# Mask products over 64 rows in the upper and lower half of the array, first norm's deviations for four tiles at once

## The chip, the cores and the metric

The kernel runs on one core of a Trainium2 chip. The metric is the device time of one execution in microseconds (us), the median of several runs. The core has five engines with instruction queues of their own, which wait for each other by semaphores: PE (TensorE, matrix products), DVE (VectorE), ACT (ScalarE), POOL (GpSimd) and SP (SyncE, which here only issues DMAs). Each engine works its instructions off in the order in which they are written.

## The reference

Two layers over x of shape 4 x 1024 x 128. The change touches only the first.

```python
x  = L0_attn_x                                   # (4, 1024, 128)
xn = _layernorm(x)                               # (x - m) / sqrt(v + 1e-5)
s  = windowed_attention(xn)                      # 16 heads of 8, rotary, query sees the 64 keys before it and itself
g  = silu(xn @ w_ternary.T * alpha + bias)
x  = x + s * g
xn = _layernorm(x)
s  = chebyshev_linear_attention(xn)              # causal prefix sums, order 6
g  = silu(_layernorm(moe_top2_of_8(xn) + xn) * ln_w + ln_b)
x  = x + s * g
```

The softmax takes the maximum of the masked scores: `scores = where(mask, scores, -1e30)`.

## The kernel before

The first layer is a pipeline over 32 tiles of 128 rows. Each engine has a function `step(head)` that is called for head = 0, 1, 2, ...; a "step h" below is that call on all engines. In one step different tiles stand at different stages: `head` itself is normalised, n = head - 1 is projected and rotated, l1 = head - 2 has its masked maxima taken, l2 = head - 3 its exponentials and weighted values, l3 = head - 4 its gate, l4 and l5 = head - 6 and head - 5 the second norm. Nothing reorders: what an engine does is the order of the lines in its `step`.

Names and lines that matter here:

- PE, `window(n, j)`, j = 0 to 3: starts the sum of one half of a tile's scores in bank `m_ps[j % 2]` with the additive mask, as a product of the identity `eyeb_sb` (128 rows, bf16) and `winm_sb` (128 rows by 512 columns; rows 64 to 127 repeat rows 0 to 63) in L858. For the first four tiles and j < 2 a second product (L860) hides the missing predecessor. `max_scores(n, j)` (L872) adds the scores by products over 32 rows. A step has two pairs of windows: windows 0 and 1, then `offsets(l2, 0)` (L886), which waits for `mm_sb`, then `max_scores` 0 and 1; later windows 2 and 3, `offsets(l2, 2)`, `max_scores` 2 and 3.
- DVE: `maxima` (L1191) four times a step; the scaling of `xn1` (L1201), which waits for POOL's `rstd1`; `bn_stats` and `bn_aggr` of tile head (L1209, L1213); rotation (L1232 to L1237); `xs` low parts (L1255, L1256); gate (L1259, L1265, L1267); L1278, the two copies that write `mm_sb`; L1283, which normalises tile head into `xn`; then L1288 and L1292.
- POOL: L507 to L512 (storing `xn1`), L518, `send(first)` (L499, indirect DMAs that scatter rows), L523 and L525 (doubling `xs`), L530 and L532 (add and power -0.5, which make `rstd` of tile head), L536 (storing `xn1t`), L541 (low part of the experts' weights), `send(second)`, L546 and L548 (`rstd1` of the second norm). The table `SENDS` gives 18 to 24 and 26 to 32 as the steps that scatter; all but two of them send two rows of indices ahead of L523 and one after L541.
- ACT: copies out of PSUM, exponentials (L608), at the end of a step `qt` and `kt` (L665, L667), then `yts` (L671), and at the start of the next the gate's tanh (L614).
- After steps 15, 23, 29 and 33 DVE runs `choose`, the routing of a group of tiles, and PE after steps 16, 24 and 30 its `count`.

SP meanwhile fills two buffers in HBM with zeros until about 170 us. The second layer and the experts follow from about 345 us and are the same in both kernels.

```python
            for n in range(NT + 2):
                if n == min(SENDS):
                    pool.wait_ge(s_zeroed, 16 * BLOCKS)
                step(Tile(0, n), *SENDS.get(n, (0, 0)))
```

Of the kernel before, what the change touches and what calls it, by code (L numbers as in the profile page):

```python
# [9 lines left out]
ALU = mybir.AluOpType  # L10
# [125 lines left out]
def program(nc, x, proj_w, ffn_w, alpha, bias0, out_w, rope, eye, win_max, win_exp, pair_sel,  # L136
            router_w, router_b, cheb_w, cheb_out_w, tri, descend, earlier, slot_tab, experts_w, b1, b2, ln_w, ln_b, out):
    ctx = ExitStack()
    with ctx:
# [27 lines left out]
        winm_sb = sb("winm_sb", [P, NG, P], BF16)  # L167
        hide_sb = sb("hide_sb", [P, NG, W], BF16)
# [17 lines left out]
        mv = sb("mv", [P, 4, 2])  # L186
        rstd = sb("rstd", [P, 4, 2])
# [156 lines left out]
        stats_ready = stage("stats_ready", 2)  # L344
# [10 lines left out]
        rstd_ready = stage("rstd_ready", 2)  # L355
# [124 lines left out]
        def _(pool):  # L480
# [3 lines left out]
            pool.dma_start(winm_sb[:, :, :], win_max).then_inc(s_masks, 16)  # L484
            pool.dma_start(pair_sb[:, :, :], pair_sel).then_inc(s_masks, 16)
# [5 lines left out]
            def send(rows):  # L491

                for i in range(sent[0], sent[0] + rows):
                    n, k = i // 2, i % 2
                    for g in range(len(GROUPS)):
                        if i == 2 * GROUPS[g][0]:
                            pool.wait_ge(s_slots, g + 1)
                    pool.wait_ge(xn1_stored.sem, 4 * (n + 1))
                    nc.gpsimd.indirect_dma_start(xbuf, bass.IndirectOffsetOnAxis(ap=slots[:, k, n:n + 1], axis=0), x16[:, n, :], None).then_inc(s_scattered, 16)  # L499
                sent[0] += rows  # L500

            def step(head, first=0, second=0):
# [23 lines left out]
                if head.exists:  # L526

                    stats_ready.wait(pool, head)
                    turn(pool, s_turn_pool)
                    nc.gpsimd.tensor_scalar(rstd[:, head.batch, 0:1], mv[:, head.batch, 1:2], EPS0, None, ALU.add).then_inc(rstd_ready.sem, 1)  # L530
                    rstd_ready.wait(pool, head, 1)
                    nc.gpsimd.tensor_tensor(rstd[:, head.batch, 1:2], rstd[:, head.batch, 0:1], half_sb[:, 0:1], ALU.pow).then_inc(rstd_ready.sem, 1)  # L532
# [40 lines left out]

            for n in range(NT + 2):
                if n == min(SENDS):
                    pool.wait_ge(s_zeroed, 16 * BLOCKS)
                step(Tile(0, n), *SENDS.get(n, (0, 0)))
# [22 lines left out]
        def _(act):  # L600
            def step(head):
# [224 lines left out]
        def _(pe):  # L826
# [9 lines left out]
            def count(g, read=NT - 1):  # L836
# [4 lines left out]
                pe.wait_ge(s_masks, 16 * 9)  # L841
# [10 lines left out]
            def window(n, j):  # L852
# [5 lines left out]
                nc.tensor.matmul(ps[:, :, :], eyeb_sb[:, :], winm_sb[:, :, :], start=True, stop=True)  # L858
# [71 lines left out]
            def step(head):  # L930
# [63 lines left out]
                if n.exists:  # L994
# [4 lines left out]
                    if n.static and n.index == 0:  # L999
                        pe.wait_ge(s_masks, 16 * 9)  # L1000
# [158 lines left out]
        def _(dve):  # L1159
# [33 lines left out]

            def step(head, placed=None):
# [10 lines left out]
                if head.exists:  # L1205
                    if head.static and head.batch == 0 and head.tau < 2:
                        dve.wait_ge(s_x[head.tau], 16)
                    turn(dve, s_turn_dve)
                    nc.vector.bn_stats(stats[:, head.batch, :], x_all[:, head.index, :]).then_inc(stats_ready.sem, 1)  # L1209
                    stats_ready.wait(dve, head, 1)  # L1210
                    rstd_ready.wait(dve, head.before(4), 1)
                    turn(dve, s_turn_dve)
                    nc.vector.bn_aggr(mv[:, head.batch, :], stats[:, head.batch, :]).then_inc(stats_ready.sem, 1)  # L1213
# [57 lines left out]
                if l1.exists:  # L1271
                    max_transposed.wait(dve, l1)
                    scored.wait(dve, l1.before(4))
                    if l1.static:
                        dve.wait_ge(s_masks, 16 * 9)
# [4 lines left out]
                if head.exists:  # L1280
# [81 lines left out]
            for n in range(8):  # L1362
                step(Tile(0, n))
            dve.wait_ge(s_x[2], 16 * (TAUS - 2))
            for n in range(8, 16):
# [169 lines left out]
def constants():  # L1535
# [19 lines left out]
    return {"rope": np.ascontiguousarray(rope), "eye": np.eye(P, dtype=f), "win_max": win_max.astype(f),  # L1555
# [53 lines left out]
```

## Time and profile before

| | us |
|---|---|
| median of 3 runs (729.42 to 731.31) | 729.83 |
| the profiled execution's own time | 731.82 |
| its span, first to last instruction | 730.0 |
| mean granted share of TensorE's clock | 0.901 |
| PE busy | 580.6 |
| DVE busy | 592.1 |
| ACT busy | 477.8 |
| POOL busy | 400.6 |

PE's busy time overlaps itself, since products are pipelined. The first layer takes the span from about 14 us to 345 us, in steps of some 9.5 us.

### The profile page before, as it was taken

What the parts mean: (1) busy time and instruction counts of PE and PEld (TensorE: products, weight loads), DVE (VectorE), ACT (ScalarE), POOL (GpSimd) and SP (SyncE); (2) the same over time, 40 slices, a digit from 0 to 9 for tenths busy, and PEclk for the clock granted to TensorE, in tenths of its full rate; (3) what the DMA queues carried; (4) which work ended last, traced back from release to release, by engine and by line L of the source; (5) the groups of instructions that cost most, each with busy time, mean ns of one, the idle gap of its engine ahead of it and who ended that gap; (6) DMA issues with size and microseconds to landing.
All of it is one profiled execution on the core that took longest, in us unless ns stands there. A gap on an engine that the chain in (4) does not pass through costs nothing.

```text
span 730.0 us, 21026 instructions
## 1 busy us (share of the span) xinstructions
PE 580.6 (80%) x7083; PEld 384.6 (53%) x7083; DVE 592.1 (81%) x1563; ACT 477.8 (65%) x1179; POOL 400.6 (55%) x625
## 2 busy tenths in 40 slices
PE   1799999988999799888535899999999998688521
PEld 0366666655666466566412466666666665353200
DVE  4588999997999789978459898888888888996396
ACT  0367777755677567556223899999999996345363
POOL 3124554442888558666870455555555553777882
PEclk9999999998999999999555899999999999679555
DMA  9999999980000000000022033333333331212141
GB/s 206 345 288 288 279 284 284 287 240 3 25 21 25 13 11 22 22 20 21 30 79 69 30 118 116 117 117 117 117 117 117 116 103 45 57 51 54 40 113 47
DMA packets 126505, 81.25 MB, mean 111 GB/s; under 512 B 10937, under 2 KB 117313, under 8 KB 126401
## 3 DMA queue, kind: packets, MB, share of 16 engines
q1 hardware_dynamic: 121264, 70.89, 32.3%
q0 software_dynamic: 5136, 9.02, 4.6%
q8 instruction: 59, 0.97, 0.5%
q14 instruction: 46, 0.37, 0.2%
HBM read 18.85 MB, written 49.55 MB: 94 GB/s over the span
## 4 chain that ended last, share of the span: by engine, by line
PE 26%; DVE 23%; ACT 19%; issue 17%; POOL 12%; DMA 2%; SPq 1%; DVEq 0%; ACTq 0%; POOLq 0%
POOL experts_sb L562 9%; PE m_ps L1077 4%; ACT rot L725 4%; DVE mneg L1191 3%; ACT pexp L727 3%; ACT vd L727 3%; PE p_ps L1031 3%; ACT vd L649 2%; PE m_ps L858 2%; PE e_ps L1089 2%; PE yq_ps L1002 2%; DVE rot L1232 2%; DVE rot L1235 2%; DVE early L1218 2%; DVE rot L1237 2%
## 5 line engine op out<-in xcount | busy, mean ns | idle before, releaser
L1191 DVE TENSOR_REDUCE mneg<-m_ps 128x4 bf16<-128x512 f32 x128 | 84.7, 682 | 19.4 <-PE m_ps L872 19.1
L608 ACT ACTIVATE pexp<-e_ps 128x512 f32<-128x512 f32 x128 | 73.2, 601 | 34.7 <-PE e_ps L905 32.3
L562 POOL DMA_INDIRECT experts_sb<-ybuf,slots x64 | 64.2, 1003 | 28.3 <-issue 19.0
L1077 PE MATMUL m_ps<-xs,wb 128*128 128x512 f16 x276 | 75.1, 382 | 3.7 <-ACT xs L735 3.7
L499 POOL DMA_INDIRECT xbuf<-x,slots x64 | 65.6, 1024 | 15.5 <-issue 12.0
L1040 PE MATMUL yq_ps<-kv,tri_sb 128*128 128x360 f32 x128 | 50.9, 526 | 9.3 <-DVE pr L1437 6.2
L922 PE MATMUL yq_ps<-pexp,vd 128*32 128x128 f32 x512 | 51.4, 293 | 2.7 <-ACT pexp L608 1.7
L556 POOL TENSOR_TENSOR pexp<-rot,pexp 128x512 f16<-128x512 f32 x24 | 27.3, 1155 | 47.4 <-DVE kv L1412 45.6
L886 PE MATMUL e_ps<-early 128*128 128x256 bf16 x256 | 51.2, 281 | 2.0 <-DVE early L1278 2.0
L507 POOL COPY xn_all<-early 128x128 f32<-128x128 f32 x32 | 13.0, 406 | 72.2 <-DVE early L1201 68.0
L1438 DVE TENSOR_REDUCE yts<-pr 128x144 f32<-128x720 f32 x32 | 44.8, 1399 | 1.1
L902 PE MATMUL e_ps<-qt,early 32*64 32x128 f16 x512 | 44.9, 223 | 0.0
L641 ACT CAST xs<-rot 128x256 f16<-128x256 f32 x32 | 13.0, 405 | 46.5 <-DVE rot L1237 46.5
L556 POOL TENSOR_TENSOR pexp<-qt,pexp 128x512 f16<-128x512 f32 x24 | 27.9, 1160 | 25.8 <-ACT pexp L727 17.2
L858 PE MATMUL m_ps<-winm_sb,eyeb_sb 128*128 128x512 bf16 x128 | 41.6, 404 | 0.0
L523 POOL COPY xs<-xs 128x128 f16<-128x128 f16 x32 | 10.4, 324 | 55.2 <-ACT xs L641 55.1
L905 PE MATMUL e_ps<-qt,early 32*64 32x64 f16 x512 | 40.3, 191 | 0.0
L1040 PEld LDWEIGHTS yq_ps<-kv,tri_sb 128*128 128x128 f32 x128 | 26.2, 212 | 25.3 <-issue 11.9
L725 ACT ACTIVATE qt<-m_ps,b1b 128x512 f32<-128x512 f32 x46 | 31.6, 687 | 12.0 <-PE m_ps L1077 9.1
L556 POOL TENSOR_TENSOR vd<-rot,vd 128x512 f16<-128x512 f32 x22 | 25.0, 1155 | 25.7 <-DVE kv L1412 25.7
L1089 PEld LDWEIGHTS e_ps<-wb,pexp 128*128 128x128 f16 x576 | 35.1, 98 | 6.8 <-POOL pexp L556 0.3
L956 PE MATMUL p_ps<-early 128*128 128x512 f32 x64 | 37.9, 675 | 0.8 <-ACT early L620 0.4
(221 smaller groups left out, 1959.4 us busy)
## 6 DMA issues: line engine op xcount, KB each, us to landing
xbuf<-zero_sb SPq DMA_DIRECT2D x71, 256.0 KB, 4.0
ybuf<-zero_sb SPq DMA_DIRECT2D x71, 256.0 KB, 4.0
wb<-experts_sb SPq DMA_DIRECT2D x46, 256.0 KB, 2.3
xs<-xbuf SPq DMA_DIRECT2D x23, 256.0 KB, 2.7
ybuf<-vd SPq DMA_DIRECT2D x23, 256.0 KB, 2.2
experts_sb<-in_experts_w SPq DMA_DIRECT2D x8, 512.0 KB, 7.5
x_all<-in_x SPq DMA_DIRECT2D x8, 256.0 KB, 4.9
xbuf<-x,slots POOLq DMA_INDIRECT x64, 2.4
```

Of the source, the lines that this page charges most:

```text
L499: nc.gpsimd.indirect_dma_start(xbuf, bass.IndirectOffsetOnAxis(ap=slots[:, k, n:n + 1], axis=0), x16[:, n, :], None).then_inc(s_scattered, 16)
L556: nc.gpsimd.tensor_tensor(hid[i % 2][:, 1, f, :], gel[f], hid[i % 2][:, 0, f, :], ALU.subtract).then_inc(s_low, 1)
L562: nc.gpsimd.indirect_dma_start(yg[:, n, k, b * C:b * C + C], None, ybuf, bass.IndirectOffsetOnAxis(ap=slots[:, k, B * n + b:B * n + b + 1] ...
L608: nc.scalar.activation(pexp[:, j, :, :], e_ps[j % 2][:, :, :], ACT.Exp, scale=float(D) ** -0.5).then_inc(exp_ready.sem, 1)
L725: nc.scalar.activation(gel[f], u_ps[f % 2], ACT.Gelu, bias=b1b[:, i % 2, f:f + 1]).then_inc(s_gelu, 1)
L858: nc.tensor.matmul(ps[:, :, :], eyeb_sb[:, :], winm_sb[:, :, :], start=True, stop=True)
L886: nc.tensor.matmul(ps[:, i, :], pair_sb[:, jp * NG + 2 * gg + i, :], mm_sb[:, n.batch, :], start=i == 0, stop=True, skip_group_check=True)
L922: nc.tensor.matmul(o, v[:, 1, :], w[:, 0:P], start=True, stop=True, skip_group_check=True)
L1040: last = nc.tensor.matmul(cc_ps[:, a, :, :], tri_sb[:, :], keys[:, :, HALF * a:HALF * a + HALF], start=True, stop=True)
L1077: last = nc.tensor.matmul(u_ps[f % 2], wb1[:, i % 2, f, a, :], xg16[:, i % 2, b, :], start=k == 0, stop=k == len(PARTS) - 1)
L1089: last = nc.tensor.matmul(d_ps[i % 2][:, b, :], hid[i % 2][:, x, f, b * P:b * P + P], wb2[:, i % 2, f, w, :], start=f == 0 and k == 0, sto ...
L1191: nc.vector.tensor_reduce(mneg[:, n.batch, j // 2, (j % 2) * NG:(j % 2) * NG + NG], m_ps[j % 2][:, :, :], AX.X, ALU.max, negate=True).then ...
```

## The change

The mask products contract over 64 rows: `twin_sb` holds two identities of 64 one above the other and side by side, and window j uses the rows 0 to 63 or 64 to 127 of `twin_sb` and `winm_sb`, by the parity of j. One more constant is loaded by a DMA of POOL.

The first norm is rearranged. DVE takes the statistics of tile head + 4 where it took those of head, and those of tiles 0 to 3 ahead of the first step. POOL makes the deviations of four tiles at once, in four operations of four columns (`first_deviations`): once ahead of the first step, and then in every fourth step, where L530 and L532 stood. ACT applies them, as an Identity with scale and bias, between the copies `kt` and `yts`; L1283 on DVE is gone.

```diff
+        twin_sb = sb("twin_sb", [P, P], BF16)
...
-        mv = sb("mv", [P, 4, 2])
-        rstd = sb("rstd", [P, 4, 2])
+        mv0 = sb("mv0", [P, 8, 2])
+        rstd0 = sb("rstd0", [P, 3, 8])
...
+            pool.dma_start(twin_sb[:, :], twin).then_inc(s_masks, 16)
...
+            def first_deviations(k):
+
+                if k >= TAUS:
+                    return
+                at = slice(4 * (k % 2), 4 * (k % 2) + 4)
+                pool.wait_ge(s_mv0, 4 * (k + 1))
+                if k > 1:
+                    xn_ready.wait(pool, Tile(k - 2, 3))
+                nc.gpsimd.tensor_scalar(rstd0[:, 0, at], mv0[:, at, 1], EPS0, None, ALU.add).then_inc(s_rstd0, 1)
+                pool.wait_ge(s_rstd0, 4 * k + 1)
+                nc.gpsimd.tensor_tensor(rstd0[:, 1, at], rstd0[:, 0, at], half_sb[:, 0:1].to_broadcast([P, 4]), ALU.pow).then_inc(s_rstd0, 1)
+                pool.wait_ge(s_rstd0, 4 * k + 2)
+                nc.gpsimd.tensor_tensor(rstd0[:, 0, at], mv0[:, at, 0], rstd0[:, 1, at], ALU.mult).then_inc(s_rstd0, 1)
+                pool.wait_ge(s_rstd0, 4 * k + 3)
+                nc.gpsimd.tensor_scalar(rstd0[:, 2, at], rstd0[:, 0, at], -1.0, None, ALU.mult).then_inc(s_rstd0, 1)
...
-                if head.exists:
-
-                    stats_ready.wait(pool, head)
-                    turn(pool, s_turn_pool)
-                    nc.gpsimd.tensor_scalar(rstd[:, head.batch, 0:1], mv[:, head.batch, 1:2], EPS0, None, ALU.add).then_inc(rstd_ready.sem, 1)
-                    rstd_ready.wait(pool, head, 1)
-                    nc.gpsimd.tensor_tensor(rstd[:, head.batch, 1:2], rstd[:, head.batch, 0:1], half_sb[:, 0:1], ALU.pow).then_inc(rstd_ready.sem, 1)
+                if head.exists and head.batch == 3:
+                    first_deviations(head.tau + 1)
...
+            first_deviations(0)
...
+                if head.exists:
+                    act.wait_ge(s_rstd0, 4 * (head.tau + 1))
+                    xn_transposed.wait(act, head.before(4))
+                    k = head.index % 8
+                    nc.scalar.activation(xn[:, head.batch, :], x_all[:, head.index, :], ACT.Identity, scale=rstd0[:, 1, k:k + 1],
+                                         bias=rstd0[:, 2, k:k + 1]).then_inc(xn_ready.sem, 1)
...
-                nc.tensor.matmul(ps[:, :, :], eyeb_sb[:, :], winm_sb[:, :, :], start=True, stop=True)
+                r = W * (j % 2)
+                nc.tensor.matmul(ps[:, :, :], twin_sb[r:r + W, :], winm_sb[r:r + W, :, :], start=True, stop=True)
...
+            def first_stats(t):
+
+                if t >= NT:
+                    return
+                if t % 4 == 0:
+                    dve.wait_ge(s_x[min(t // 4, 2)], 16 if t < 8 else 16 * (TAUS - 2))
+                    if t >= 8:
+                        dve.wait_ge(s_rstd0, 4 * (t // 4 - 1))
+                turn(dve, s_turn_dve)
+                nc.vector.bn_stats(stats[:, t % 4, :], x_all[:, t, :]).then_inc(s_stats0, 1)
+                dve.wait_ge(s_stats0, t + 1)
+                turn(dve, s_turn_dve)
+                nc.vector.bn_aggr(mv0[:, t % 8, :], stats[:, t % 4, :]).then_inc(s_mv0, 1)
...
+                first_stats(head.index + 4)
...
-                if head.exists:
-                    rstd_ready.wait(dve, head)
-                    xn_transposed.wait(dve, head.before(4))
-                    nc.vector.tensor_scalar(xn[:, head.batch, :], x_all[:, head.index, :], mv[:, head.batch, 0:1], rstd[:, head.batch, 1:2],
-                                            ALU.subtract, ALU.mult).then_inc(xn_ready.sem, 1)
...
+            for t in range(4):
+                first_stats(t)
```

POOL at the start of the program, before and then now (constants' DMAs, the deviations, the first copy of values; in brackets what an instruction waits for):

```order
L488 DMA early<-in_win_exp 64x256 x4
L530 ISA [waits stats_ready]
L530 TENSOR_SCALAR rstd<-mv 128x1
L532 TENSOR_TENSOR rstd<-rstd,half_sb 128x1 [waits rstd_ready]
L518 COPY vd<-vd 128x256
```

```order
L491 DMA early<-in_win_exp 64x256 x4
L513 ISA
L513 TENSOR_SCALAR rstd0<-mv0 128x4 [waits s_mv0]
L515 TENSOR_TENSOR rstd0<-rstd0,half_sb 128x4 [waits s_rstd0]
L517 TENSOR_TENSOR rstd0<-mv0,rstd0 128x4 [waits s_rstd0]
L519 TENSOR_SCALAR rstd0<-rstd0 128x4 [waits s_rstd0]
L537 COPY vd<-vd 128x256
```

Two operations of one column have become four operations of four columns, and they wait for the statistics of four tiles.

POOL in a step that does not scatter, before and then now, from the doubling of `xs` to the deviations of the second norm:

```order
L523 COPY xs<-xs 128x16x8
L525 COPY xs<-xs 128x16x8
L530 TENSOR_SCALAR rstd<-mv 128x1
L532 TENSOR_TENSOR rstd<-rstd,half_sb 128x1
L536 COPY xn1t_all<-early 128x128
L541 TENSOR_TENSOR split_sb<-experts_sb,split_sb 128x2x128
L546 TENSOR_SCALAR rstd1<-mv1 128x1
L548 TENSOR_TENSOR rstd1<-rstd1,half_sb 128x1
```

```order
L542 COPY xs<-xs 128x16x8
L544 COPY xs<-xs 128x16x8
L550 COPY xn1t_all<-early 128x128
L555 TENSOR_TENSOR split_sb<-experts_sb,split_sb 128x2x128
L560 TENSOR_SCALAR rstd1<-mv1 128x1
L562 TENSOR_TENSOR rstd1<-rstd1,half_sb 128x1
```

The copy L536 and the subtraction L541 (now L550 and L555) follow the doubling at once; in every fourth step the four operations L513 to L519 stand between L544 and L550 instead.

ACT at the end of a step and the start of the next, before and then now (`kt`, the new `xn`, `yts`, the gate's tanh, an exponential):

```order
L667 COPY early1<-yq_ps 128x4x128
L671 COPY yts<-yq_ps 128x256
L614 ACTIVATE ez<-early1 128x128
L608 ACTIVATE pexp<-e_ps0 128x512
```

```order
L682 COPY early1<-yq_ps 128x4x128
L687 ACTIVATE early<-x_all,rstd0 128x128
L692 COPY yts<-yq_ps 128x256
L629 ACTIVATE ez<-early1 128x128
L623 ACTIVATE pexp<-e_ps0 128x512
```

The normalised tile (L687) now stands ahead of the copy of `yts`.

## Rows read from the trace of the kernel before

**Rows 1.** Page, costliest groups: count, then busy us, mean ns of one.

```profile
L858 PE MATMUL m_ps<-winm_sb,eyeb_sb 128*128 128x512 bf16 x128 | 41.6, 404 | 0.0
```

**Rows 2.** Waits, 100 to 340 us: who waited for whom; total us, times, longest us.

```profile
DVE mneg L1191 <- PE m_ps L872: 13.8, 20, 2.3
...
PEld e_ps L886 <- DVE early L1278: 7.4, 18, 0.7
```

**Rows 3.** Timeline, end of step 20: start us, us, what, [idle before, releaser].

```profile
207.36 0.60 DVE L1278 COPY early<-t_ps 8x256 bf16<-8x256 bf16 x2
207.47 0.61 PE L858 MATMUL m_ps<-winm_sb,eyeb_sb 128*128 128x512 bf16 x2
...
207.99 0.35 DVE L1283 TENSOR_SCALAR early<-x_all,mv,rstd 128x128 f32<-128x128 f32 x1
208.01 0.11 PEld L886 LDWEIGHTS e_ps<-early 128*128 128x128 bf16 x2 [0.42 <-DVE early L1278]
...
208.34 0.43 PE L872 MATMUL m_ps<-early,qt 32*64 32x128 f16 x16
...
208.79 1.29 DVE L1191 TENSOR_REDUCE mneg<-m_ps 128x4 bf16<-128x512 f32 x2 [0.29 <-PE m_ps L872]
```

**Rows 4.** Timeline, step 13, which does not scatter.

```profile
130.33 0.22 POOL L530 TENSOR_SCALAR rstd<-mv 128x1 f32<-128x1 f32 x1
...
130.61 0.28 DVE L1256 TENSOR_TENSOR xs<-rot,xs 128x128 f16<-128x128 f32 x1
130.64 0.68 POOL L532 TENSOR_TENSOR rstd<-rstd,half_sb 128x1 f32<-128x1 f32 x1
...
131.52 0.67 POOL L541 TENSOR_TENSOR split_sb<-experts_sb,split_sb 128x256 f16<-128x256 f32 x1
...
131.95 0.39 DVE L1267 TENSOR_TENSOR x_all<-x_all,sg 128x128 f32<-128x128 f32 x1
```

**Rows 5.** Timeline, step 32, which has no tile left for L530 and L532.

```profile
332.60 0.71 POOL L541 TENSOR_TENSOR split_sb<-experts_sb,split_sb 128x256 f16<-128x256 f32 x1
332.70 0.75 DVE L1256 TENSOR_TENSOR xs<-rot,xs 128x128 f16<-128x128 f32 x1
...
334.49 0.29 DVE L1267 TENSOR_TENSOR x_all<-x_all,sg 128x128 f32<-128x128 f32 x1
```

**Rows 6.** Timeline, POOL's end of step 19, which scatters, and DVE after it.

```profile
199.70 0.57 POOL L548 TENSOR_TENSOR rstd<-rstd,half_sb 128x1 f32<-128x1 f32 x1
...
200.43 0.28 DVE L1201 TENSOR_SCALAR early<-early,rstd 128x128 f32<-128x128 f32 x1
```

**Rows 7.** Groups by shape, POOL, 660 to 730 us: power and add of four columns.

```profile
L572 POOL TENSOR_TENSOR logits<-logits,half_sb 128x4 f32<-128x4 f32 x3 | 4.4, 1482 | 0.2
L570 POOL TENSOR_TENSOR logits<-logits 128x4 f32<-128x4 f32 x3 | 1.8, 590 | 4.9 <-DVE logits L1472 4.9
```

**Rows 8.** Groups, ACT, 660 to 730 us: Identity with scale and bias from SBUF.

```profile
L764 ACT ACTIVATE xs<-xn_all,logits 128x128 f32<-128x128 f32 x32 | 13.0, 480 | 4.7 <-DVE logits L1479 4.6
```

**Rows 9.** Timeline, ACT at the start of step 14.

```profile
134.49 0.60 ACT L608 ACTIVATE pexp<-e_ps 128x512 f32<-128x512 f32 x1 [0.86 <-PE e_ps L905]
```

**Rows 10.** Timeline, the first tile's norm.

```profile
13.91 0.29 DVE L1209 BATCH_NORM_STATS2 stats<-x_all 128x6 f32<-128x128 f32 x1
...
14.35 0.18 DVE L1213 BATCH_NORM_AGGREGATE mv<-stats 128x2 f32<-128x6 f32 x1
...
14.81 0.24 POOL L530 TENSOR_SCALAR rstd<-mv 128x1 f32<-128x1 f32 x1 [8.57 <-DVE mv L1213]
...
15.77 0.40 DVE L1283 TENSOR_SCALAR early<-x_all,mv,rstd 128x128 f32<-128x128 f32 x1 [1.24 <-POOL rstd L532]
```

**Rows 11.** Timeline after `choose` and `count`: DVE waits for PE; a slow mask pair.

```profile
167.42 0.69 DVE L1191 TENSOR_REDUCE mneg<-m_ps 128x4 bf16<-128x512 f32 x1 [2.24 <-PE m_ps L872]
...
178.21 1.03 PE L858 MATMUL m_ps<-winm_sb,eyeb_sb 128*128 128x512 bf16 x2
```

**Rows 12.** Windows: length, then busy us (instructions) of PE, PEld, DVE, ACT, POOL, granted clock, DMA.

```profile
178.00:188.00 10.00, 9.62 (x156) 6.26 (x155) 7.85 (x27) 6.14 (x18) 5.43 (x11) 0.91 0.05 17
```

More of the change, by code:

```diff
@@ L133, in turn, with program @@
     engine.sem_inc(sem, 1)
-def program(nc, x, proj_w, ffn_w, alpha, bias0, out_w, rope, eye, win_max, win_exp, pair_sel,
+def program(nc, x, proj_w, ffn_w, alpha, bias0, out_w, rope, eye, twin, win_max, win_exp, pair_sel,
             router_w, router_b, cheb_w, cheb_out_w, tri, descend, earlier, slot_tab, experts_w, b1, b2, ln_w, ln_b, out):
@@ L342, in program @@
         xn1t_copied = stage("xn1t_copied")
-        stats_ready = stage("stats_ready", 2)
+        s_stats0 = sem("s_stats0")
+        s_mv0 = sem("s_mv0")
         xn_ready = stage("xn_ready")
@@ L353, in program @@
         logits_ready = stage("logits_ready")
-        rstd_ready = stage("rstd_ready", 2)
+        s_rstd0 = sem("s_rstd0")
         parts_doubled = stage("parts_doubled", 2)
@@ L840, in count @@
                 pe.wait_ge(s_chosen, g + 1)
-                pe.wait_ge(s_masks, 16 * 9)
+                pe.wait_ge(s_masks, 16 * 10)
                 yt_copied.wait(pe, Tile(0, read))
@@ L999, in step @@
                     if n.static and n.index == 0:
-                        pe.wait_ge(s_masks, 16 * 9)
+                        pe.wait_ge(s_masks, 16 * 10)
                     for i in range(2 * NG):
@@ L1204, in step @@
                     place(placed)
-                if head.exists:
[L1206 to L1213, printed above, removed]
+                first_stats(head.index + 4)
                 if l5.exists:
@@ L1274, in step @@
                     if l1.static:
-                        dve.wait_ge(s_masks, 16 * 9)
+                        dve.wait_ge(s_masks, 16 * 10)
                     mt = tb_ps[0:NPAIR, 0:2 * P].rearrange("p (c a q) -> p a c q", c=2, a=2)
@@ L1279, in step @@
                                               mt[:, a, :, :].unsqueeze(1).to_broadcast([NPAIR, 2, 2, W])).then_inc(maxima_placed.sem, 1)
-                if head.exists:
-                    rstd_ready.wait(dve, head)
-                    xn_transposed.wait(dve, head.before(4))
-                    nc.vector.tensor_scalar(xn[:, head.batch, :], x_all[:, head.index, :], mv[:, head.batch, 0:1], rstd[:, head.batch, 1:2],
-                                            ALU.subtract, ALU.mult).then_inc(xn_ready.sem, 1)
                 if l4.exists:
@@ L1360, in owners @@
                 nc.vector.tensor_tensor(owner[:, 1, :], rk[0:1, PASSES:2 * PASSES], passes, ALU.add).then_inc(s_owner, 1)
[L1362 to L1365, printed above, removed]
+            for t in range(4):
+                first_stats(t)
+            for n in range(16):
                 step(Tile(0, n))
@@ L1554, in constants @@
     f = np.float32
-    return {"rope": np.ascontiguousarray(rope), "eye": np.eye(P, dtype=f), "win_max": win_max.astype(f),
+    return {"rope": np.ascontiguousarray(rope), "eye": np.eye(P, dtype=f), "twin": np.tile(np.eye(W, dtype=f), (2, 2)), "win_max": win_max.astype(f),
             "win_exp": win_exp.astype(f), "pair_sel": sel.astype(f),
```

## The prediction

> **What bounds the kernel now.** I read the waits of the first layer's steady part first, then the timeline around the longest of them, then the timelines of POOL. The waits [rows 2] say that DVE's first maxima of a step wait for PE's L872 (13.8 us in 20 waits), and that PE's L886, which stands just ahead of L872 in PE's queue, waits for DVE's L1278 (18 waits). So the step is a ring between two engines. [Rows 3] show one turn: L1278 ends at 207.96, L886 loads at 208.01, L872 starts at 208.34, DVE's L1191 at 208.79. From there DVE works on nearly without a gap until the next L1278, some 8.7 us later. DVE's work from L1191 to L1278 plus the 0.83 us from L1278 to L1191 is the step of 9.5 us; whatever lies outside that ring costs or gives nothing. The mask pair (207.47 to 208.08) ends within 0.1 us of L1278, so PE is close behind, but it is second. Only after DVE's `choose` and PE's `count` is PE first: DVE's L1191 then waits 2.24 us [rows 11].
>
> **The mask products.** Two products take 0.61 us from start to end [rows 3], one 0.40 [rows 1]: the second costs 0.21. That halves of the array can run side by side is shown by L872: sixteen products of 128 columns are, in columns, four of L858's, and would take over 0.8 us in a row; they take 0.43 [rows 3], with the same two banks as output. So I expect 0.21 back per pair, less what a change of tile shape costs. L886's two products have the columns of one L858, 0.21, and yet L872, the next shape, starts 0.33 after L886's load [rows 3]: 0.12 for a change of shape. Now L858 (64 rows) is followed by L886 (128 rows), so 0.21 - 0.12 = 0.1 is left per pair. In the common step the first pair ends beside L1278 and L886 waits for L1278 anyway: nothing. The second pair lies where DVE is late with other work: nothing. It counts in the eight or so steps around `choose` where PE is first: five at 0.1, and three where the pair runs at 1.03 us instead of 0.61 (granted clock 0.91 in [rows 12], so partly at the lower of its two levels) at 0.3. **-1.4 us.** For the first four tiles L858 alternates with the full-height L860, so nothing runs side by side and three changes of shape are added; three of those steps have PE on the path, at 0.1 a change: 3 x 0.3 = **+0.9** (0 to 1.5; no row shows a product of 64 rows).
>
> The Trainium skill (TensorEngine Tiling (Array Packing), Key Properties) says that changing the tiling mode, not merely the tile, drains TensorE, which speaks against a third shape between two others. The 0.12 us above agrees with it; without it the two terms would be -2.3 and 0, and the sum 1.8 us lower.
>
> **The start.** The first tile's norm is on the path: everything waits for it. Now `xn` of tile 0 needs the statistics of four tiles. A pair L1209, L1213 takes 0.62 from 13.91 to the end of L1213 at 14.53 [rows 10]; three more at about 0.6: +1.8. POOL then needed 0.24, a handover of 0.09 and 0.59, from 14.81 to the start of L1283 at 15.77 [rows 10]. With four columns the power takes 1.48 and a two-operand operation 0.59 [rows 7]; the chain is 0.24 + 1.48 + 0.59 + 0.24 and three handovers of 0.08, 2.8 us, where it was 0.9: +1.9. ACT's Identity takes 0.48 [rows 8] for DVE's 0.40: +0.1. **+3.8** (2.5, if four columns cost hardly more than one, to 4.3). The three pairs are saved again where tiles run out, in steps 28 to 31, at 0.6 of DVE each; but there POOL, full with scatters, holds `xs` and so PE back, and only PE's 0.2 of wait can be had: **-0.8** (to -2.4).
>
> **L1283 off DVE.** It comes after L1278 [rows 3], while DVE waits for PE: DVE's idle 0.29 becomes 0.6, and nothing is won. Only where `choose` follows it does the DVE end of a step set the time: three times 0.3: **-0.9**. On ACT the new Identity stands ahead of `yts` and the gate's tanh; ACT then idles 0.86 ahead of its first exponential [rows 9], which covers 0.48. Without that cover each step would lose up to 0.5.
>
> **POOL, in the steps without deviations.** Here lies the cost that the diff doesn't tell. In step 32 the trace of before has the order of now, as no tile is left for L530 and L532: L541 starts at 332.60, DVE's L1256, with two operands in SBUF, at 332.70, and takes 0.75 us instead of 0.28 [rows 4, 5]. It ends 0.14 after L541 does. The same holds for L1267 in step 13: L541 runs until 132.19, L1267, begun at 131.95, ends at 132.34, 0.15 later, and takes 0.39 [rows 4], where it takes 0.29 undisturbed [rows 5]. So a two-operand instruction of DVE that meets a running L541 waits until it is over. L530 and L532, of one column, do not hold DVE: L1256 runs in 0.28 beside L532 [rows 4]. Now L530 and L532 go, and L541 moves from 131.52 to about 130.6, right onto L1256, which starts at 130.61. That is +0.47 on L1256, -0.10 on L1267: +0.37 on the ring. Steps that do not scatter and make no deviations: 5, 6, 8, 9, 10, 12, 13, 14 and 25, nine; step 4 at +0.2, where L1267 gains more back; 16 and 17 stand beside `choose` and take half. 9 x 0.37 + 0.2 + 0.4 = **+3.9** (0, if L1256 slips past L541, to 5). In steps that scatter, POOL is later, and L541 lands on L1267 instead of after it: +0.09 in eight steps: **+0.7**.
>
> **POOL, in every fourth step.** The four operations take 2.8 for 0.9: +1.9 us. Without scatters (steps 3, 7, 11, 15) POOL has over 2 us to spare ahead of the next L1201: nothing. With scatters, in steps 19, 23 and 27, L548 ends at 200.27 and DVE's L1201, which waits for it, starts at 200.43 [rows 6]: 0.1 to spare. DVE stands at L1201 with its whole queue behind it, so steps 19 and 27 lose 1.8 each; in step 23 `choose` covers it. **+3.6** (0.5, if four columns cost hardly more than one, to 3.8).
>
> **Sum.** -1.4 + 0.9 + 3.8 - 0.8 - 0.9 + 3.9 + 0.7 + 3.6 = +9.8 us. The profiled execution took 731.82, so 741.6 by its measure; the median of the runs is 2.0 lower, so 739.6.
>
> **Rivals.**
> - PE sets the step. The mask pair ends as late as L1278 [rows 3]; if PE is the one that counts, both pairs pay 0.1 in 28 steps, -5.6, and DVE's new stalls lie in its idle time. With the start at +4.7 and -3.1 for the rest it gives -4.0, 725.8: faster. It decides if L886 is no longer found waiting for L1278. Against it are 18 such waits [rows 2]. 11%.
> - POOL costs little: the power of four columns comes near that of one (L532 takes 0.68 in step 13 [rows 4]) and L1256 gets ahead of L541. Then the start is +3.4 with the alternating shapes, the scatters +1.2 and the rest -3.1: +1.5, 731.3, no difference that can be told. 14%.
> - The halves do not run side by side. Then the 0.1 and 0.3 turn into a loss of 0.12 in eight steps: +2.4 on the sum, 742. Against it is L872's 0.43 us. 7%.
> - PE's clock falls in common steps, since PE waits longer in each. At the lower level a pair takes 0.42 more [rows 11], with L886 and L872 about 1 us a step; in 20 steps +20, 760. For it: the stretch after `choose`, where PE had waited, has 0.91 [rows 12]. Against it: PE's waits in a common step grow by well under 1 us. 3%.
>
> **How the numbers follow.** The forecast, 65%: 739.6, and by its terms' bounds, which will not all fall to one side at once, from 731 to 743. The range is 730.5 to 743.5; it leaves out the first rival, the last, and a few per cent beyond the bounds, 2 in 10. Within 0.3% (about what a measurement of this kernel can tell from no change) means 727.6 to 732.0. Faster 0.11, same 0.14, slower 0.75.
>
> **What would show it.** In the changed profile: xn of tile 0 done at about 20.0 instead of 16.2; L1256's successor at about 0.75 us in nine steps and its steps at 9.8 instead of 9.4; DVE waiting some 1.8 us for POOL's second-norm deviations after steps 19 and 27; both products of a mask pair starting together; L886 still waiting for L1278's successor. Wrong it would be if L1256 stays at 0.28, if the four operations take well under 2 us, or if DVE's wait for L872 at the start of a step vanishes.

## The result: 2% slower, more than forecast

The changed kernel takes 746.55 us (median of 4 runs, 744.21 to 746.91), the kernel before in the same job 730.4. The ratio is 1.0194 (95% interval 1.0169 to 1.0218). The forecast was 739.6 with a range to 743.5: the sign was right, the size too small by 7 us. The profiled execution took 746.91 us with a span of 745.1, which is 15.1 more than before.

**Where the 15.1 us arise.** The start of a step is the start of DVE's first L1213 in it (L1191 before), read from both timelines:

| start of step | before, us | after, us | lag | what lies between |
|---|---|---|---|---|
| 2 | 24.66 | 26.45 | +1.8 | the first norm |
| 5 | 50.55 | 54.53 | +4.0 | the first four tiles |
| 20 | 199.23 | 205.39 | +6.2 | steps mostly without scatters |
| 21 | 208.79 | 218.10 | +9.3 | step 20, behind deviations, with scatters too |
| 23 | 227.95 | 239.44 | +11.5 | steps 21 and 22, scatters |
| 28 | 282.52 | 295.79 | +13.3 | of it +1.2 in step 26 |
| 29 | 292.08 | 307.25 | +15.2 | step 28, behind deviations |
| 33 | 336.68 | 351.64 | +15.0 | steps 29 to 32; behind them nothing changes |

**The ring stands.** Waits of the kernel after, 100 to 340 us (total us, times, longest), answering to [rows 2]:

```profile
DVE mneg L1213 <- PE m_ps L894: 19.0, 20, 2.8
...
PEld e_ps L908 <- DVE early L1306: 8.2, 17, 0.6
...
DVE early L1237 <- POOL rstd L562: 1.6, 2, 0.9
```

DVE's first maxima wait for PE's L894, and L908 ahead of it waits for DVE's L1306, as before. The third line is new. Timeline at the end of step 11, answering to [rows 3]:

```profile
119.68 0.60 DVE L1306 COPY early<-t_ps 8x256 bf16<-8x256 bf16 x2
...
119.85 0.39 PE L880 MATMUL m_ps<-winm_sb,twin_sb 64*128 64x512 bf16 x2
...
120.33 0.11 PEld L908 LDWEIGHTS e_ps<-early 128*128 128x128 bf16 x2 [0.39 <-DVE early L1306]
...
120.66 0.43 PE L894 MATMUL m_ps<-early,qt 32*64 32x128 f16 x16
121.11 0.69 DVE L1213 TENSOR_REDUCE mneg<-m_ps 128x4 bf16<-128x512 f32 x1 [0.55 <-PE m_ps L894]
```

Both mask products run at the same time: the pair takes 0.39 us where it took 0.61. Nobody gains by it, since L908 waits for L1306. And the time that DVE saves at L1283's old place is idle time now, 0.55 us for 0.29.

**Step 12, which does not scatter**, timeline, answering to [rows 4]:

```profile
126.11 0.29 POOL L542 COPY xs<-xs 128x128 f16<-128x128 f16 x1 [1.51 <-ACT xs L656]
126.34 0.29 POOL L544 COPY xs<-xs 128x128 f16<-128x128 f16 x1
126.58 0.29 POOL L550 COPY xn1t_all<-early 128x128 f32<-128x128 f32 x1
126.68 0.33 DVE L1283 TENSOR_TENSOR xs<-rot,xs 128x128 f16<-128x128 f32 x1
126.83 0.71 POOL L555 TENSOR_TENSOR split_sb<-experts_sb,split_sb 128x256 f16<-128x256 f32 x1
126.94 0.75 DVE L1284 TENSOR_TENSOR xs<-rot,xs 128x128 f16<-128x128 f32 x1
...
127.61 0.28 DVE L1287 SCALAR_TENSOR_TENSOR early<-ez,early 128x128 f32<-128x128 f32 x1
```

L555 (L541 before) meets L1284 (L1256 before), which ends 0.15 us after it and takes 0.75 us for 0.28. The step takes 9.80 us (121.11 to 130.91) where before it took 9.40.

**Step 21, which scatters**, timeline:

```profile
223.67 0.46 DVE L1283 TENSOR_TENSOR xs<-rot,xs 128x128 f16<-128x128 f32 x1
224.05 1.01 DVE L1284 TENSOR_TENSOR xs<-rot,xs 128x128 f16<-128x128 f32 x1
224.09 0.31 POOL L542 COPY xs<-xs 128x128 f16<-128x128 f16 x1
224.33 0.30 POOL L544 COPY xs<-xs 128x128 f16<-128x128 f16 x1
224.56 0.30 POOL L550 COPY xn1t_all<-early 128x128 f32<-128x128 f32 x1
224.82 0.77 POOL L555 TENSOR_TENSOR split_sb<-experts_sb,split_sb 128x256 f16<-128x256 f32 x1
224.99 0.75 DVE L1287 SCALAR_TENSOR_TENSOR early<-ez,early 128x128 f32<-128x128 f32 x1
```

Here two of DVE's instructions are held one after the other: L1284, although it starts 0.04 us ahead of L542, until L550 is over, 1.01 us, then L1287 until L555 is, 0.75. The step takes 10.67 us for 9.61. Steps 21, 22 and 26 cost 1.06, 1.12 and 1.18 us by this.

**Step 20, behind deviations**, timeline: POOL's deviations of step 19 delay L562, and so L1237; then L1284 is held as in step 21; later in the step PE runs at the lower clock.

```profile
206.98 0.57 POOL L562 TENSOR_TENSOR rstd<-rstd,half_sb 128x1 f32<-128x1 f32 x1
207.58 0.29 DVE L1237 TENSOR_SCALAR early<-early,rstd 128x128 f32<-128x128 f32 x1 [0.91 <-POOL rstd L562]
...
212.35 1.01 DVE L1284 TENSOR_TENSOR xs<-rot,xs 128x128 f16<-128x128 f32 x1
...
217.42 0.66 PE L894 MATMUL m_ps<-early,qt 32*64 32x128 f16 x16
```

Windows of the kernel after (length, then busy us and instructions of PE, PEld, DVE, ACT, POOL, then granted clock):

```profile
34.00:41.00 7.00, 7.00 (x81) 3.62 (x79) 3.16 (x10) 1.79 (x6) 0.00 (x0) 0.53 1.12 325
...
214.00:219.00 5.00, 4.35 (x72) 2.90 (x73) 3.14 (x11) 2.61 (x7) 1.77 (x3) 0.66 0.06 16
```

In 214 to 219 us the granted clock is 0.66, a mixture of 2.4 and 1.2 GHz, and L894 takes 0.66 us instead of 0.43. In 34 to 41 us it is 0.53, nearly all at 1.2 GHz; in this stretch lie the 2.3 us that step 3 takes more than before.

**The start**, timeline, answering to [rows 10] (the statistics of tiles 0 and 3, then POOL and ACT):

```profile
12.55 0.29 DVE L1225 BATCH_NORM_STATS2 stats<-x_all 128x6 f32<-128x128 f32 x1
...
14.68 0.18 DVE L1228 BATCH_NORM_AGGREGATE mv<-stats 128x2 f32<-128x6 f32 x1
...
15.30 1.05 POOL L515 TENSOR_TENSOR rstd<-rstd,half_sb 128x4 f32<-128x4 f32 x1
16.44 0.19 POOL L517 TENSOR_TENSOR rstd<-mv,rstd 128x4 f32<-128x4 f32 x1
...
17.07 0.49 ACT L687 ACTIVATE early<-x_all,rstd 128x128 f32<-128x128 f32 x1 [13.10 <-POOL rstd L519]
```

From the first statistics to the finished `xn` it takes 5.0 us, where it took 2.26 (13.91 to 16.17): +2.75. But the first statistics start 1.36 us earlier in this execution, so `xn` is done at 17.56 us, only 1.39 later than before (the prediction had about 20.0). Those 1.36 us lie within what the start varies by: in the ten profiled kernels with the new norm the first statistics start anywhere from 12.04 to 13.99 us.

### The profile page after: what moved, and what is told of

It is laid out like the page before. It is cut to its first block, busy times and chain, and to the rows that moved or that the text cites. A ratio compares the mean times of both kernels' runs of the same rounds, so it can differ in the third digit from the quotient of the medians.

```text
span 745.1 us, 20970 instructions
## 1 busy us (share of the span) xinstructions
PE 588.4 (79%) x7083; PEld 382.9 (51%) x7083; DVE 594.3 (80%) x1531; ACT 490.2 (66%) x1211; POOL 387.6 (52%) x594
## 4 chain that ended last, share of the span: by engine, by line
DVE 25%; PE 24%; issue 19%; ACT 16%; POOL 12%; DMA 1%; SPq 1%; DVEq 0%; ACTq 0%; POOLq 0%
POOL experts_sb L576 8%; PE m_ps L1099 4%; ACT rot L746 4%; DVE mneg L1213 3%; ACT pexp L748 3%; ACT vd L748 3%; PE p_ps L1053 3%; PE e_ps L908 2%; PE p_ps L978 2%; PE e_ps L1111 2%; DVE xs L1284 2%; PE m_ps L894 2%; ACT early L724 2%; DVE rot L1260 2%; DVE rot L1263 2%
## 5 line engine op out<-in xcount | busy, mean ns | idle before, releaser
L1213 DVE TENSOR_REDUCE mneg<-m_ps 128x4 bf16<-128x512 f32 x128 | 84.7, 682 | 29.5 <-PE m_ps L894 29.4
L908 PE MATMUL e_ps<-early 128*128 128x256 bf16 x256 | 53.1, 289 | 5.7 <-DVE early L1306 4.7
L978 PE MATMUL p_ps<-early 128*128 128x512 f32 x64 | 41.7, 738 | 0.7 <-DVE mneg L1213 0.4
L542 POOL COPY xs<-xs 128x128 f16<-128x128 f16 x32 | 9.8, 306 | 59.4 <-ACT xs L656 59.4
L949 PE MATMUL yq_ps<-pexp,vd 128*32 128x64 f32 x512 | 38.5, 230 | 0.0
```

What stands on the lines that cost most here:

```text
L908: nc.tensor.matmul(ps[:, i, :], pair_sb[:, jp * NG + 2 * gg + i, :], mm_sb[:, n.batch, :], start=i == 0, stop=True, skip_group_check=True)
L978: nc.tensor.matmul(p_ps[:, :], xnt[:, n.batch, :], wp[:, :], start=True, stop=True).then_inc(projected.sem, 1)
L1213: nc.vector.tensor_reduce(mneg[:, n.batch, j // 2, (j % 2) * NG:(j % 2) * NG + NG], m_ps[j % 2][:, :, :], AX.X, ALU.max, negate=True).then ...
```

## Experiments

Theory A is that of the prediction, widened by what the profile after shows: DVE's ring is stretched where POOL's split, and now its copies too, move onto DVE's two-operand instructions, and by deviations in two scattering steps, and by the start. In these jobs the kernel before took 732.0 to 732.8 us, so ratios are compared; the changed kernel's is 1.0194.

**The norm alone, the mask alone.**

The first is the changed kernel with this edit; the second is the kernel before with the same edit the other way round, and with the constant `twin_sb` that it needs.

```diff
-                nc.tensor.matmul(ps[:, :, :], twin_sb[r:r + W, :], winm_sb[r:r + W, :, :], start=True, stop=True)
+                nc.tensor.matmul(ps[:, :, :], eyeb_sb[:, :], winm_sb[:, :, :], start=True, stop=True)
```

> The changed kernel with the mask product put back to 128 rows; only the four-tile deviations and ScalarE's application stay. Theory A (the loss is VectorE's ring, stretched by GpSimd's two copies and the split landing on L1283, L1284 and L1287, plus the first four tiles and the late L1237 of steps 19 and 27): the halves gave almost nothing in the ring, so the time stays near the changed kernel's 746.5, at 744 to 748, and L1284 still takes 0.75 us in steps 5 to 14. Theory B (the loss comes from the products on half the array: the change of shape in steps of tiles 0 to 3 and the clock drops behind it): 731 to 735.

> The kernel before with the mask product over 64 rows and nothing else. Theory A: the ring is VectorE's, the two halves start side by side but the first L1213 has idle time to spare, so 729 to 732 (0 to -1.4 against 730.4). Theory B: 740 to 748.

The norm alone took 745.64 us, ratio 1.0168 (1.0116 to 1.022); the mask alone 733.46, 1.0025 (0.9998 to 1.0051). So the norm's part brings the loss, the halves bring no gain, and theory B falls. The mask alone is 1.5 us slower where A expected 0 to 1.4 us less, though its interval still takes in no change: in its timeline step 3 takes 2.3 us more, as in the changed kernel, and the rest of the layer runs nearly as before (1.0 us more from step 4 to step 33). Step 3 holds the projection of a tile, in the mask alone:

```profile
36.30 2.08 PE L959 MATMUL p_ps<-early 128*128 128x512 f32 x2
```

This pair takes 1.13 us in the kernel before. The norm alone has no such loss in step 3.

**An extra pair on POOL.** The changed kernel with more work for POOL, at the old place of L530 and L532:

```diff
                 if head.exists and head.batch == 3:
                     first_deviations(head.tau + 1)
+                elif head.exists:
+                    nc.gpsimd.tensor_scalar(dum[:, 0:1], half_sb[:, 0:1], 1.0, None, ALU.add).then_inc(s_dum, 1)
...
+                    nc.gpsimd.tensor_tensor(dum[:, 1:2], dum[:, 0:1], half_sb[:, 0:1], ALU.pow).then_inc(s_dum, 1)
```

> The changed kernel with a pair of 128x1 operations (an add and a power on a scratch tile, used by nobody) put back on GpSimd where the old pair stood, in the steps that have no four-tile deviations. Theory A: the pair keeps L550 and L555 off L1283, L1284 and L1287, so L1284 falls from 0.75 (ten or so steps) and 1.01 (four scatter steps) to 0.28 us; 9 x 0.40 + 4 x 1.1 = 8 us less, 737 to 740, although GpSimd does more work. Theory C (GpSimd's place in the step costs little; ScalarE's added operation, the start and the clock make the loss): 746 to 748.

Measured: 739.72 us, ratio 1.0103 (1.0069 to 1.0136); by the ratios 0.9% or some 6.7 us less than the changed kernel, for some 1 us more work a step on POOL. In its timeline of step 12 the pair stands beside L1283, L1284 and L1287 (here L1294, L1295, L1298), which take 0.28 us each, and the split comes after them:

```profile
125.80 0.33 POOL L552 TENSOR_SCALAR dum<-half_sb 128x1 f32<-128x1 f32 x1
125.96 0.28 DVE L1295 TENSOR_TENSOR xs<-rot,xs 128x128 f16<-128x128 f32 x1
126.16 0.28 DVE L1298 SCALAR_TENSOR_TENSOR early<-ez,early 128x128 f32<-128x128 f32 x1
126.22 0.66 POOL L555 TENSOR_TENSOR dum<-dum,half_sb 128x1 f32<-128x1 f32 x1
...
127.32 0.67 POOL L566 TENSOR_TENSOR split_sb<-experts_sb,split_sb 128x256 f16<-128x256 f32 x1
127.35 0.78 DVE L1306 TENSOR_TENSOR x_all<-x_all,sg 128x128 f32<-128x128 f32 x1
```

The operations that the change takes away had a use beside their result: they kept the copies and the split off L1284 and L1287. Theory C falls. The gain is not in this very step: here the split meets the residual addition (0.78 us for 0.29), and the step takes 9.85 us, as in the changed kernel. In steps 9, 10, 13 and 14 the addition starts just ahead of the split and takes 0.29; there it is the split that waits (0.81 or 0.82 us for 0.67), and they take 9.31 or 9.32 us for 9.80.

**The same in the kernel before.** Nothing is added or taken away in the kernel before; the pair L530, L532 goes behind L541:

```diff
-                if head.exists:
-
-                    stats_ready.wait(pool, head)
...
                     nc.gpsimd.tensor_tensor(split_sb[:, :, 1, :], experts_sb[:, blocks, :], split_sb[:, :, 0, :], ALU.subtract).then_inc(weights_split.sem, 1)
+                if head.exists:
+
+                    stats_ready.wait(pool, head)
...
+                if l3.exists:
                     send(second)
```

> The kernel before with its pair L530, L532 moved behind the split subtraction L541, so that L536 and L541 come right behind L525 as in the changed kernel; nothing is added or removed. Theory A: L1256 rises from 0.28 to 0.75 us in a dozen steps without scatters (+0.4 each, +4.8) and to 1.0 in about eight scatter steps (+1.1 each, +8.8): 738 to 745. Theory C: 730 to 732.

Measured: 749.97 us, ratio 1.0249 (1.0202 to 1.0296). The order alone costs at least as much as the whole change (1.0194, and the intervals overlap). Steps 5 to 15 take 0.26 to 0.42 us more each, and most scattering steps about 1.1 (step 22 takes 10.67 us for 9.55; step 21 even 11.89 for 9.61, with a granted clock of 0.87). The mechanism was priced by A too low: it expected 745 at most. One scattering step:

```profile
211.18 1.01 DVE L1257 TENSOR_TENSOR xs<-rot,xs 128x128 f16<-128x128 f32 x1
211.23 0.30 POOL L523 COPY xs<-xs 128x128 f16<-128x128 f16 x1
211.46 0.29 POOL L525 COPY xs<-xs 128x128 f16<-128x128 f16 x1
211.69 0.29 POOL L529 COPY xn1t_all<-early 128x128 f32<-128x128 f32 x1
211.95 0.76 POOL L534 TENSOR_TENSOR split_sb<-experts_sb,split_sb 128x256 f16<-128x256 f32 x1
212.11 0.75 DVE L1260 SCALAR_TENSOR_TENSOR early<-ez,early 128x128 f32<-128x128 f32 x1
```

**A bare wait.** What keeps L1284 out in a scattering step: the lack of the old pair's 0.9 us, or three copies without a wait between them? The changed kernel with a wait:

```diff
+                if n.exists:
+                    parts_doubled.wait(pool, n, 2)
                 if l4.exists:
                     xn1t_copied.wait(pool, l4)
```

> The changed kernel with one wait more on GpSimd and no operation: ahead of L550 it waits for its own copies L542 and L544 of the step (a gap of about 0.1 us). Theory G (in scatter steps VectorE's L1284 is kept out because three copies follow each other without a wait): L1284 falls from 1.01 to about 0.3 us in four steps, 3 to 4.4 us less than 746.5, while the steps without scatters keep L1284 at 0.75, held by L555: 742 to 744. Theory H (it takes the whole 0.9 us of the old pair): 746 to 748.

Measured: 743.0 us (740.64 to 744.53), ratio 1.0158 (1.0096 to 1.0221). The interval reaches over the changed kernel's ratio, so the time alone doesn't decide; the timeline does. One scattering step:

```profile
223.24 0.28 DVE L1286 TENSOR_TENSOR xs<-rot,xs 128x128 f16<-128x128 f32 x1
223.28 0.39 POOL L542 COPY xs<-xs 128x128 f16<-128x128 f16 x1
223.44 0.37 DVE L1289 SCALAR_TENSOR_TENSOR early<-ez,early 128x128 f32<-128x128 f32 x1
223.62 0.34 POOL L544 COPY xs<-xs 128x128 f16<-128x128 f16 x1
224.14 0.29 POOL L552 COPY xn1t_all<-early 128x128 f32<-128x128 f32 x1 [0.19 <-POOL xs L544]
```

L1284 (here L1286) takes 0.28 us in the scattering steps, and now L542 is the one that waits, 0.39 us for 0.31. Steps 21 and 22 take 9.84 us each, for 10.67 in the changed kernel; they stay above the 9.61 and 9.55 of the kernel before, since the split now meets the residual addition, which takes 0.57 or 0.58 us for 0.29. Step 20, where the wait for POOL and the lower clock remain, takes 11.64 for 12.71. Theory G holds for the scattering steps. In the others L1284 takes 0.38 and the hold of 0.75 moves on to L1287, so nothing is won there.

**The second norm's pair first.** A remedy that costs nothing: in the changed kernel L560 and L562 go from the end of the step to its middle.

```diff
+                if l5.exists:
+                    gate_steps.wait(pool, l5, 8)
...
                 if head.exists and head.batch == 3:
                     first_deviations(head.tau + 1)
```

And on top of it, ahead of L550:

```diff
+                if l3.exists:
+                    gate_steps.wait(pool, l3, 3)
```

> The changed kernel with GpSimd's pair for the second norm (L560, L562) moved ahead of the four-tile deviations, to where the old pair of the first norm stood. Nothing is added or removed. Theory A: the pair does in every step what the added pair did (L1284 back to 0.28 us, L1287 to 0.28 or 0.37: -8 against 746.5), and L1237 no longer waits for L562 behind the deviations in steps 20 and 28 (waits of 0.9 us and a clock drop behind them: -2 to -4): 734 to 738. Theory D (the losses of rows 19 and 27 are clock drops that the order on GpSimd doesn't touch): 738 to 741, as with the added pair.

> The same, and GpSimd waits for VectorE's residual addition L1295 (third gate step) before it starts L550 and L555, so that no two-operand operation of VectorE meets them. Theory A: L1295 falls from about 0.39 to 0.29 us in a dozen steps and L1287 from 0.37 to 0.28 in eight: 1 to 2 us less than the run before it, 732 to 737. Rival E (the split L555 comes late for ScalarE's next copy and the stall passes to ScalarE): 738 or more, with ScalarE waiting for L555.

The first took 735.64 us, ratio 1.0057 (1.0033 to 1.008): by the ratios 1.4% or some 10 us less than the changed kernel, by an order of six lines. Steps 20 and 28 cost nothing any more (9.58 and 9.38 us; 12.71 and 11.46 in the changed kernel), and L1237 no longer waits for POOL. Theory D falls: in this order both steps run at full clock (granted 1.00). The wait for POOL is not by itself what lowers the clock, though: with the extra pair (e3) both steps have the wait and a granted clock of 1.00 (10.53 and 10.01 us), and with the norm alone (e1) steps 22 and 26, which have the hold and no wait, are granted 0.87 and take 11.86 and 11.95 us. The gate took 735.44, 1.0061 (1.0034 to 1.0089), no difference (A expected 1 to 2 us, rival E 738 or more), although it does free the residual addition (0.29 us in all 32 tiles; 0.39 in many tiles before, [rows 4]): some of it shows in the steps (9.31 to 9.41 us in steps 9 to 13, where the run before it has 9.30 to 9.61), too little for the runs to tell.

**The statistics out of the ring.** On top of e6, on DVE, from behind L1237 to behind L1315 (and POOL's deviations to the end of its step):

```diff
-                first_stats(head.index + 4)
...
                     nc.vector.bn_aggr(mv1[:, l3.batch, :], stats1[:, l3.batch, :]).then_inc(gate_steps.sem, 1)
+                first_stats(head.index + 4)
```

And on top of that, tile 0's deviation alone ahead of tiles 1 to 3, on POOL, and 128 rows in the first four tiles, on PE:

```diff
-            first_deviations(0)
+            deviate(0, 1, 1, s_rstdA, 0, 0)
+            deviate(1, 3, 4, s_rstd0, 0, 0)
...
+                if n.first:
+                    nc.tensor.matmul(ps[:, :, :], eyeb_sb[:, :], winm_sb[:, :, :], start=True, stop=True)
+                else:
```

> The same, and VectorE takes the statistics for a tile four steps ahead (L1225, L1228) behind the last operation of its step, in front of the first reduction L1213, where the changed kernel leaves it idle for 0.55 us; the four-tile deviations go to the end of GpSimd's step. Theory A (the ring runs from VectorE's L1306 over TensorE's L908 and L894 back to L1213, and the pair's 0.58 us in the ring moves into that idle time): 0.4 to 0.55 us less in each of 28 steps, 11 to 15 us less than the run before it, 717 to 725, below both kernels. Rival F (TensorE sets the step as soon as VectorE's part shrinks): 728 to 734, with L1213 idle again behind L894.

> The same, with tile 0's deviation computed alone ahead of tiles 1 to 3, and the mask product over 128 rows in the first four tiles, where the 64-row form alternates with the hiding product. Theory A: the start is 1.5 to 2.7 us earlier and the extra 0.2 to 0.4 us in each of the first four rows is gone; the half clock at 34 to 41 us (2.3 us in row 2) goes too if the half products brought it: 3 to 6 us less than the run before it. Rival: 0 to 2 us, if the first projection's other inputs set the start.

The first took 732.08 us, ratio 0.9998 (0.9964 to 1.0032): 3.4 us less than the run before it, where A expected 11 to 15. Its timeline, end of step 11:

```profile
116.48 0.26 DVE L1227 BATCH_NORM_STATS2 stats<-x_all 128x6 f32<-128x128 f32 x1
...
116.88 0.18 DVE L1230 BATCH_NORM_AGGREGATE mv<-stats 128x2 f32<-128x6 f32 x1
117.11 1.29 DVE L1215 TENSOR_REDUCE mneg<-m_ps 128x4 bf16<-128x512 f32 x2
...
119.79 0.42 DVE L1261 TENSOR_TENSOR rot<-p_ps,rope_sb 128x256 f32<-128x256 f32 x1 [0.31 <-PE p_ps L980]
```

The statistics stand where DVE was idle, and L1215 follows with no gap. Steps 9 to 11 take 8.92 or 8.93 us instead of 9.31 to 9.41. But DVE now waits 0.31 us for PE's projection further on, which is late in its turn: the time is that of rival F (728 to 734), by another wait than the one that it named.

The second took 725.54 us, ratio 0.9889 (0.983 to 0.9948): 6.5 us less, where A expected 3 to 6, and faster than both kernels. Step 5 starts at 49.40 us there, for 54.89 in e7.

**What the halves are worth there.** The same kernel with one of the two lines for all tiles:

```diff
-                if n.first:
-                    nc.tensor.matmul(ps[:, :, :], eyeb_sb[:, :], winm_sb[:, :, :], start=True, stop=True)
-                else:
-                    nc.tensor.matmul(ps[:, :, :], twin_sb[r:r + W, :], winm_sb[r:r + W, :, :], start=True, stop=True)
+                nc.tensor.matmul(ps[:, :, :], twin_sb[r:r + W, :], winm_sb[r:r + W, :, :], start=True, stop=True)
```

is e10_halves_all; e11_halves_none has the other line, with `eyeb_sb` and 128 rows.

> The fastest version so far (725.5), with the 64-row mask product in the first four tiles too. Theory I (in the first four tiles the half products, alternating with the 128-row hiding product, bring a lower granted clock at about 34 to 41 us): row 2 takes 2.3 us more, as in every kernel with half products there, 727 to 729. Rival: no difference, 724 to 726.5, and the clock of that stretch is chance.

> The fastest version so far (725.5), with the 128-row mask product in all tiles: only the first norm's part of the change is left. Theory A: with VectorE's part of the ring shorter, TensorE waits less, and a pair of mask products that no longer runs side by side (0.22 us a pair, two pairs a step, of which those ahead of L908 and L894 lie in the ring) costs 0.1 to 0.3 us in each of 24 steps: 728 to 732. Rival: VectorE still sets the step and the halves are worth nothing, 724 to 727.

With halves in all tiles it takes 730.75 us, ratio 0.9961 (0.9927 to 0.9995), more than either forecast for it; with none 721.06, ratio 0.9848 (0.9789 to 0.9908). Without the first half of the change the kernel is fastest, 9.7 us below the same kernel with it: both of the forecasts for that run, too, missed, and were too high. The third tile's projection shows what step 3 loses, with halves in all tiles and with halves from tile 4 on:

```profile
36.70 2.08 PE L986 MATMUL p_ps<-early 128*128 128x512 f32 x2
```

```profile
34.03 1.13 PE L989 MATMUL p_ps<-early 128*128 128x512 f32 x2
```

Eight of the profiled kernels have halves in the first four tiles, and all eight take 2.2 to 2.6 us more in step 3 than the kernel before; e1, e4, e8 and e11 have none there and take at most 0.3 more. Later, 42 to 335 us, windows of e10 and then of e11:

```profile
42.00:335.00 293.00, 269.80 (x4758) 185.72 (x4756) 253.31 (x841) 211.09 (x588) 164.57 (x353) 0.97 0.45 125
```

```profile
42.00:335.00 293.00, 268.39 (x4779) 188.66 (x4779) 256.11 (x860) 211.72 (x590) 167.71 (x357) 0.99 0.46 127
```

The granted clock is 0.97 in e10 and 0.99 in e11. From step 4 to step 33 e10 takes 3.4 us more, and steps 16, 24 and 31 alone make 3.7 of it, where the granted clock is 0.84, 0.71 and 0.73 in e10 and 1.00, 0.85 and 1.00 in e11: no cost of the halves beyond the clock is seen in this stretch. Of the other 5.4 us between the two profiled executions 3.0 lie in steps 2 and 3, 0.5 ahead of them, and 1.9 behind step 33, where the two kernels are the same.

That halves in the first four tiles go with a lower clock in step 3 is seen in all kernels side by side; why is not shown by these runs. That they lower it from 42 us on is not shown: the kernel before and e4, both without halves, have 0.98 and 0.97 in the same window, and e9, with halves, has 0.99.

## Why the prediction missed

**Right.** The ring (L908 still waits for L1306, 17 times). The mask pair side by side, 0.39 us for 0.61, with no gain in the common step. L1283's place turned into idle time, 0.55 us. The hold of L1284 by L555 in steps without scatters: 0.75 us in steps 8 to 10 and 12 to 14, and 0.39 or 0.40 on the step for the 0.37 of the sum. The late L1237 in steps 20 and 28, as a mechanism. The -0.9 ahead of `choose`, in sum: steps 15, 23 and 29 are shorter by 0.36, 0.09 and 0.41. The 0.1 for a change of shape: from one mask product to the next, with the full-height hiding product between them, it takes 0.86 us in e10 (31.58 to 32.44) and 0.62 in e11 (31.06 to 31.68), which is 0.12 for each of two changes. The order of POOL in step 32 of the trace before [rows 5] was a true picture of what came, and e4 shows that this order is enough for a loss of this size.

**The term that failed: POOL in steps that scatter, +0.7.** The prediction put L541 behind L1256 there, onto L1267, at 0.09 in eight steps. Measured are 1.06, 1.12 and 1.18 in steps 21, 22 and 26, and 1.07 of what step 20 loses (12.71 us, and 11.64 in e9, which takes only the hold of L1284 away): 4.4 us in four steps. I followed one instruction, the split, to its new place. What moved was the whole run of POOL's instructions: with the pair gone, L542, L544, L550 and L555 stand behind each other without a wait, and DVE meets them with two instructions in turn, 1.01 and 0.75 us. e3, e5 and e9 take this away in three ways, e4 makes it in the kernel before.

The Trainium skill (SBUF — State Buffer, SBUF: two separate sides) says that VectorE and GpSimd share a pair of ports under an exclusive lock, and that whichever of a VectorE instruction with two inputs in SBUF and a GpSimd instruction that reads SBUF starts first has it for the whole instruction. Step 12 agrees: L555 starts 0.11 us ahead of L1284, which ends 0.15 us after it. Step 21 does not: L1284 starts 0.04 us ahead of L542, and is the one that is held, over the ends of L542 and L544, until L550 is over. Here the measurement decides.

**The terms that were mis-sized.**
- Deviations in steps that scatter, +3.6: steps 20 and 28 lose 3.15 and 1.90 us, but the wait for POOL is only 1.4 of these 5.0. In e3, which keeps the wait in both steps and has neither the hold nor a lower clock there, they lose 0.97 and 0.45. The wait is smaller than forecast, 0.91 us in step 20, since the power of four columns takes 1.04 to 1.13 and the product 0.19 to 0.2 instead of 1.48 and 0.59 [rows 7]. Of the rest 1.07 is the hold in step 20, counted above, and some 2.6 the clock, which fell in both steps (0.66 in 214 to 219 us): the sum had no term for it, and the prediction had it only as a rival with 3%, for common steps.
- The first norm, +3.8: 2.75 from statistics to `xn`, for the same reason. The first four tiles, +0.9: step 3 alone is +2.3, by the granted clock and not by the changes of shape. That the two together came out at 4.0 at step 5, near the forecast 4.7, is in part luck: the statistics started 1.36 us earlier in this execution, and the two errors go opposite ways.
- The halves later, -1.4: nothing was seen of it. The mask alone is 1.5 us above the kernel before, the changed kernel (1.0194) not below the norm alone (1.0168), e10 9.7 us above e11: in no pair are halves the faster side.
- Late steps, -0.8: -0.2 from step 29 to step 33.

By stretches, forecast and measured: the start 4.7 and 4.0; steps 5 to 19 some 1.6 (3.9 - 0.9 - 1.4) and 2.2; steps 20 to 28 4.3 and 9.0, of which the hold in four scattering steps is 4.4 for 0.7, the wait for the deviations 1.4 for 3.6, and the lower clock in steps 20 and 28 some 2.6 for nothing (0.6 more lie in steps 23 to 25 and 27); the end -0.8 and -0.2. Together 9.8 and 15.0.

The rivals: "PE sets the step" falls with 17 waits of L908 for DVE; "POOL costs little" was half right on the power and wrong on L1256; the halves do run side by side; the clock rival had the right cause in the wrong place: it cost most in steps 3, 20 and 28, and steps 5 to 15 run at full clock.

**What stays open.** Why L1284 gets in ahead of L542 when a wait stands two instructions later on POOL (e9), although L1284 has started some 40 ns ahead of L542 in both cases. Why halves in the first four tiles go with a lower granted clock in step 3; a run with halves there and without the alternation with the full-height product would tell more. And what makes the clock fall in one step with a stretched ring and not in another.

## What to carry to other kernels

When operations leave an engine, look at what closes up behind them, as a run and not as one instruction, and at what the other engine does at that moment: here two small operations less, in three steps of four, made DVE wait. In a ring, time won beside the ring is idle time; something from inside has to be moved there, as the statistics were in e7. And each half of a change wants its own run, once more after each remedy: the norm's half, which made the loss, brings 1.5% in another order and without the other half.

## What was not expected of the hardware

- A wait with no operation on POOL took VectorE's two-operand subtraction from 1.01 to 0.28 us in the scattering steps (e9).
- POOL's power of four columns takes 1.04 to 1.13 us here, that of one 0.55 to 0.71; another power of four columns in the same kernel took 1.48 [rows 7].
- A product over 64 rows at 0.39 us a pair, side by side, made no kernel faster, and in the first four tiles it went with a lower clock (2.08 us for 1.13 on the projection in step 3).
